# Attention rounds with probabilities in eight slots, one weighted sum for all heads, and k made after the second scores

## The chip, the core and the metric

One core of a Trainium2 chip runs the whole program. The metric is the device time of one execution in microseconds (us). TensorE (PE) has a matmul record and a weight-load record (PEld); VectorE is DVE, ScalarE is ACT, GpSimd is POOL, and SyncE (SP) issues the DMAs.

## What is computed

The input is `x` of 32 graphs with 256 nodes and 256 features each, and one adjacency matrix of 256 x 256 for all. Four layers follow one another, each with its residual and a normalisation over the features: `x = layernorm(x + layer(x))`. Layers 0 and 2 are a message passing and a graph attention of one head; the change doesn't touch them. Layers 1 and 3 are an attention of eight heads of width 32:

```python
q, k, v = (split_heads(h @ W.T + b) for W, b in ((Wq, bq), (Wk, bk), (Wv, bv)))
scores = einsum('bhqd,bhkd->bhqk', q, k) / sqrt(32)
attn   = softmax(where(adj == 0, -inf, scores), axis=-1)
out    = einsum('bhqk,bhkd->bhqd', attn, v)      # heads side by side, 256 wide
return out @ Wo.T + bo
```

## The kernel before, in words

The five engines run written-out programs of their own, and meet at semaphores only. Every layer goes over its 32 graphs in a pipeline: `step(g)` of an engine is one round, in which the engine does its share for graph g (`now`), for g + 1 (`after`), for g - 1 (`before`), for g - 2 and for g + 2. The rounds are written out at the two ends of a layer, and the middle is a loop of two rounds a turn (`run_layers`). There is no planner: within a round the order of the calls in `step` is the order of the engine, and an engine takes its instructions in that order.

For one graph of an attention layer the stages are these:

- x is transposed by TensorE (L400, four instructions) into PSUM bank X, and split by ScalarE (`xt_h`, L408) and VectorE (`xt_l`, L413) into a high and a low part, so that a product at full precision takes three passes. q, k, v and the output projection are twelve such matmuls each (L236). q goes through bank X; k, v and the output share bank PROJ.
- `scores` (L712) makes the scores of four heads at once, on row tiles of 32 of the array, into four banks. It is called twice a graph. The kernel lists 16 matmuls for a call.
- `masked_max` (L914, VectorE, two instructions a head) adds the mask, writes the scores into `probs` and the row maximum; `exps` (L841, ScalarE, two a head, each with a read of its sum) turns `probs` into exponentials.
- `transpose_probs` (L725, TensorE, four a head) transposes a head into PSUM bank PT. There is one such bank, so the transposition of a head waits until the head before it is copied out. The copy into `probs_t` is made by VectorE for even heads (`pt_even`, L922) and by ScalarE for odd heads (`pt_odd`, L849).
- `pv` (L740) is the weighted sum, on column tiles of 32, 16 listed matmuls for four heads. It is called twice a graph, for heads 0 to 3 and for 4 to 7.
- The sums of the exponentials are inverted (L927), spread (POOL, L647), transposed (L753) through bank X, copied (`recip_t`, L855) and multiplied into the weighted sum (`o_t`, L933); the product is split by ScalarE (`o_t_h`, L861) and POOL (`o_t_l`, L655), and projected. `y_sum` (L941), the statistics (L431, L439) and POOL's normalisation (L446 to L458) end the graph.

`probs` and `probs_t` have four slots, head h lies in slot h % 4. So head h + 4 can be written only when head h was transposed, and `pt_even` and `pt_odd` of a head wait for the weighted sum that read the slot (`pv_done`, two a graph).

The order of TensorE's round before: scores 0 to 3 of g; transposition of head 7 of g - 1; q of g + 1; weighted sum of heads 4 to 7 of g - 1; head 0; reciprocals of g - 1; first half of k; head 1; second half of k; head 2; scores 4 to 7; head 3; v; weighted sum of heads 0 to 3; head 4; x of g + 2; first half of the output of g - 1; head 5; second half; head 6. "T0" to "T7" stand below for the transpositions of the heads 0 to 7.

Of the kernel before, what the change touches and what calls it, by code (L numbers as in the profile page):

```python
# [20 lines left out]
P = 128  # L21
# [3 lines left out]
H = 8  # L25
# [77 lines left out]
def graph_layers_kernel(nc, x, adj, L0_W, L0_b, L1_Wq, L1_bq, L1_Wk, L1_bk, L1_Wv, L1_bv, L1_Wo, L1_bo,  # L103
# [3 lines left out]
    with ctx:  # L107
# [31 lines left out]
        probs = sb("probs", [P, 4, NT, N])  # L139
        probs_t = sb("probs_t", [P, 4, NT * N])  # L140
# [466 lines left out]
        class Attention(Layer):  # L607
# [30 lines left out]
            def gpsimd(self, pool):  # L638
# [33 lines left out]
            def tensor(self, pe):  # L672
# [44 lines left out]
                def transpose_probs(g, h):  # L717
# [5 lines left out]
                    for kt in range(NT):  # L723
                        for qt in range(NT):
                            last = nc.tensor.transpose(  # L725
                                ps[:, BANK_PT, kt * N + qt * P:kt * N + (qt + 1) * P],
                                probs[:, h % 4, qt, kt * P:(kt + 1) * P], ident[:])
                    last.then_inc(S["pt_ps"], 1)

                def pv(g, ot):  # L730

                    if ot == 0:
                        pe.wait_ge(S["v_ready"], g.count(1, 1))
                        wait(pe, S["o_ready"], g.count())
                    pe.wait_ge(S["pt_even"], g.count(H // 2, 2 * ot + 2))
                    pe.wait_ge(S["pt_odd"], g.count(H // 2, 2 * ot + 2))
                    for kt in range(NT):
                        for a in range(HG):
                            h = ot * HG + a
                            last = nc.tensor.matmul(ps[a * DH:(a + 1) * DH, BANK_O, ot * N:(ot + 1) * N],  # L740
                                                    v_sb[:, g.par, kt, h * DH:(h + 1) * DH],
                                                    probs_t[:, h % 4, kt * N:(kt + 1) * N],
                                                    start=(kt == 0), stop=(kt == NT - 1))
                    last.then_inc(S["pv_done"], 1)
# [27 lines left out]
                def step(g):  # L772
                    now, after, before = g.has(0), g.has(1), g.has(-1)
                    if now:
                        scores(g, 0)
                    if before:
                        transpose_probs(g + -1, 7)
                    if after:
                        q(g + 1)
                    if before:  # L780
                        pv(g + -1, 1)
                    if now:
                        transpose_probs(g, 0)
                    if before:
                        transpose_recip(g + -1)
                    if after:
                        k(g + 1, 0)
                    if now:
                        transpose_probs(g, 1)
                    if after:  # L790
                        k(g + 1, 1)
# [4 lines left out]
                    if after:  # L796
                        v(g + 1)
                    if now:
                        pv(g, 0)
                        transpose_probs(g, 4)  # L800
                    if g.has(2):
# [7 lines left out]
                    if now:  # L809
                        transpose_probs(g, 5)  # L810
                    if before:
                        project_out(g + -1, 1)
                    if now:
                        transpose_probs(g, 6)
                return step

            def scalar(self, act):
# [10 lines left out]
                def v_copy(g):  # L828
                    act.wait_ge(S["v_ps"], g.count(1, 1))
                    wait(act, S["pv_done"], g.count(2, -2))  # L830
# [4 lines left out]
                def exps(g, h):  # L835
# [3 lines left out]
                    for qt in range(NT):  # L839
                        j = NT * h + qt  # L840
                        last = nc.scalar.activation(probs[:, h % 4, qt, :], probs[:, h % 4, qt, :], ACT.Exp,  # L841
# [4 lines left out]
                def pt_odd(g, h):  # L846
                    act.wait_ge(S["pt_ps"], g.count(H, h + 1))
                    wait(act, S["pv_done"], g.count(2, h // HG))
                    nc.scalar.activation(probs_t[:, h % 4, :], ps[:, BANK_PT, :], ACT.Copy  # L849
# [13 lines left out]
                def step(g):  # L863
# [8 lines left out]
                    if now:  # L872
                        exps(g, 2)
                    if before:
                        recip_t_copy(g + -1)
                    if now:
                        exps(g, 3)
                        pt_odd(g, 1)
                    if before:
                        o_high(g + -1)  # L880
                    if now:
                        pt_odd(g, 3)
                        exps(g, 4)
                        exps(g, 5)
                    if after:
                        v_copy(g + 1)
                    if now:
                        exps(g, 6)
                    if g.has(2):
                        self.act_xt_high(act, g + 2, S["v_ps"])  # L890
                    if now:
                        exps(g, 7)
                        pt_odd(g, 5)
                return step

            def vector(self, dve):
# [10 lines left out]
                def masked_max(g, h):  # L907

                    dve.wait_ge(S["scores_ps"], g.count(2, h // HG + 1))
                    wait(dve, S["pt_ps"], g.count(H, h - 3))  # L910
                    part(dve)
                    for qt in range(NT):
                        j = NT * h + qt
                        last = nc.vector.tensor_tensor_reduce(  # L914
                            probs[:, h % 4, qt, :], ps[:, BANK_S + h % HG, qt * N:(qt + 1) * N],
# [3 lines left out]
                def pt_even(g, h):  # L919
                    dve.wait_ge(S["pt_ps"], g.count(H, h + 1))  # L920
                    wait(dve, S["pv_done"], g.count(2, h // HG))
                    nc.vector.tensor_copy(probs_t[:, h % 4, :], ps[:, BANK_PT, :]).then_inc(S["pt_even"], 1)  # L922
# [6 lines left out]
                def normalize_o(g):  # L929
                    dve.wait_ge(S["pv_done"], g.count(2, 2))  # L930
# [13 lines left out]
                def step(g):  # L944
                    now, after, before = g.has(0), g.has(1), g.has(-1)
                    if before:
                        pt_even(g + -1, 6)
                        recip_sums(g + -1)
                    if g.has(-2):
                        y_sum(g + -2)  # L950
                    if now:
                        masked_max(g, 0)
                        masked_max(g, 1)
                        masked_max(g, 2)
                        masked_max(g, 3)
                        pt_even(g, 0)
                    if before:
                        normalize_o(g + -1)
                    if after:
                        k_copy(g + 1)  # L960
                    if now:
                        pt_even(g, 2)
                    if g.has(-2):
                        self.dve_stats(dve, g + -2)
                    if now:
                        masked_max(g, 4)
                        masked_max(g, 5)
                        masked_max(g, 6)
                        masked_max(g, 7)
                        pt_even(g, 4)  # L970
# [296 lines left out]
```

## Time and profile before

| | |
|---|---|
| median of 3 runs | 1559.81 us (1558.37 to 1562.78) |
| profiled execution | 1558.92 us, span 1557.0 us |
| busy share of the span | PE 86%, PEld 70%, DVE 69%, ACT 66%, POOL 38% |
| mean granted clock of TensorE | 0.976 |
| chain that ended last, by engine | ACT 39%, PE 28%, DVE 15%, issue 14% |

The table is of one execution; the busy share is a mean over four layers. Of the 1557 us the two attention layers take about 575 us each (scores of the first graph at 192.87 us, last transposition of reciprocals at 764.62 us in layer 1). The chain is read backwards from the last instruction: at each step to what released it.

### The profile page before, as it was taken

How to read it: one execution, taken by the hardware profiler on the slowest of the kernel's cores; microseconds unless marked ns; L12 is line 12 of the kernel's file. 1: busy time of each engine (PE TensorE's matmuls, PEld its weight loads, DVE VectorE, ACT ScalarE, POOL GpSimd, SP SyncE). 2: the span in 40 equal slices, each digit the busy share in tenths (PEclk: the TensorE clock that was granted, in tenths of full speed). 3: DMA queues.
4: the chain of work that ended last, by engine and by line, in shares of the span. 5: the costliest groups of instructions: out<-in, count | busy, mean ns of one | idle time of the engine just before them, and what ended most of it. 6: DMA issues, size and time to landing. Idle time of an engine off the chain costs nothing.

```text
span 1557.0 us, 39679 instructions
## 1 busy us (share of the span) xinstructions
PE 1342.5 (86%) x11768; PEld 1095.0 (70%) x11768; DVE 1069.7 (69%) x3841; ACT 1032.7 (66%) x3187; POOL 588.5 (38%) x912
## 2 busy tenths in 40 slices
PE   6999788888888888888579996888888888888884
PEld 5888666766766767677479885677767676676663
DVE  5888566676766766667469995667667677676673
ACT  3444367677777776777458784676767767777773
POOL 3555413343433433334313333134434334343343
PEclk8999999999999999999779999999999999999998
DMA  4333200001000000000012221000010000100000
GB/s 133 106 116 108 87 15 29 29 28 40 27 27 27 27 35 32 27 27 20 35 61 103 108 98 71 22 29 28 28 40 27 27 27 27 40 27 27 27 21 28
DMA packets 50732, 71.68 MB, mean 46 GB/s; under 512 B 6000, under 2 KB 26096, under 8 KB 50672
## 3 DMA queue, kind: packets, MB, share of 16 engines
q1 hardware_dynamic: 50672, 70.93, 12.7%
q8 instruction: 31, 0.51, 0.1%
q14 instruction: 29, 0.24, 0.0%
HBM read 12.20 MB, written 8.39 MB: 13 GB/s over the span
## 4 chain that ended last, share of the span: by engine, by line
ACT 39%; PE 28%; DVE 15%; issue 14%; DMA 1%; POOL 1%; DVEq 1%; ACTq 1%; SPq 0%; POOLq 0%
ACT probs L841 26%; PE ps L236 12%; PE ps L725 8%; PE ps L712 6%; ACT probs_t L849 5%; DVE stats L431 3%; ACT q_sb L824 3%; DVE probs_t L922 2%; DVE probs L914 2%; ACT xt_h L408 2%; ACT v_sb L831 2%; ACT recip_t L855 1%; PE ps L400 1%; DVE probs L1115 1%; DVE mean_var L439 1%
## 5 line engine op out<-in xcount | busy, mean ns | idle before, releaser
L841 ACT ACTIVATE probs<-probs,neg_max 128x256 f32<-128x256 f32 x1024 | 507.8, 499 | 35.6 <-DVE neg_max L914 35.5
L725 PE MATMUL ps<-ident,probs 128*128 128x128 f32 x2048 | 326.9, 282 | 91.9 <-ACT probs_t L849 87.2
L914 DVE CUSTOM_DVE_ANT_0 probs<-ps,mask 128x256 f32<-128x256 f32 x1024 | 362.7, 420 | 24.5 <-PE ps L712 19.5
L725 PEld LDWEIGHTS ps<-ident,probs 128*128 128x128 f32 x2048 | 221.1, 141 | 211.4 <-ACT probs L841 137.6
L849 ACT ACTIVATE probs_t<-ps 128x512 f32<-128x512 f32 x256 | 151.1, 590 | 292.6 <-PE ps L725 292.6
L922 DVE COPY probs_t<-ps 128x512 f32<-128x512 f32 x256 | 177.0, 692 | 158.7 <-PE ps L725 154.8
L655 POOL TENSOR_TENSOR o_t_l<-o_t,o_t_h 128x512 fp32r<-128x512 f32 x64 | 81.4, 1272 | 333.5 <-ACT o_t_h L861 333.5
L841 ACT ACTIVATION_READ_ACCUMULATOR probs<-probs,neg_max 128x1 f32 x1024 | 195.5, 191 | 0.0
L647 POOL TENSOR_SCALAR recip_rep<-recip,defined 128x256 f32<-128x256 f32 x128 | 59.5, 475 | 316.8 <-DVE recip L927 316.8
L712 PE MATMUL ps<-k_sb,q_sb 32*128 32x256 f32 x2048 | 149.9, 407 | 19.2 <-issue 17.4
L458 POOL TENSOR_SCALAR y_out<-y_sb,mean_var,rstd 128x256 f32<-128x256 f32 x128 | 155.1, 1217 | 16.7 <-POOL rstd L450 16.7
L740 PE MATMUL ps<-probs_t,v_sb 128*32 128x256 f32 x2048 | 137.9, 387 | 4.7 <-ACT probs_t L849 4.7
L413 DVE TENSOR_TENSOR xt_l<-ps,xt_h 128x512 fp32r<-128x512 f32 x96 | 66.1, 688 | 105.4 <-ACT xt_h L408 105.4
L712 PEld LDWEIGHTS ps<-k_sb,q_sb 32*128 32x128 f32 x2048 | 94.5, 187 | 45.3 <-issue 42.5
L446 POOL TENSOR_SCALAR var_eps<-mean_var 128x2 f32<-128x2 f32 x128 | 24.5, 191 | 241.6 <-DVE mean_var L439 241.4
L933 DVE TENSOR_TENSOR o_t<-ps,recip_t 128x512 f32<-128x512 f32 x64 | 44.3, 692 | 76.2 <-ACT recip_t L855 69.7
L450 POOL TENSOR_TENSOR rstd<-var_eps,minus_half 128x2 f32<-128x2 f32 x128 | 90.9, 710 | 10.8 <-POOL var_eps L446 0.3
L492 POOL TENSOR_TENSOR x_res<-x_in,bias_o 128x256 f32 (+1 forms) x128 | 91.9, 739 | 7.2 <-DMA x_res<-y_out 7.2
L400 PE MATMUL ps<-ident,x_in 128*128 128x128 f32 x512 | 78.9, 278 | 16.1 <-DMA x_in<-x_res 12.4
L740 PEld LDWEIGHTS ps<-probs_t,v_sb 128*32 128x32 f32 x2048 | 54.1, 109 | 44.6 <-issue 6.5
L914 DVE DVE_READ_ACCUMULATOR2_ANT neg_max<- 128x1 f32 x1024 | 85.2, 83 | 0.0
L903 DVE TENSOR_SCALAR k_sb<-ps,bias_k 128x256 f32<-128x256 f32 x128 | 56.0, 479 | 36.2 <-PE ps L236 36.2
(181 smaller groups left out, 3396.4 us busy)
## 6 DMA issues: line engine op xcount, KB each, us to landing
x_res<-y_out SPq DMA_DIRECT2D x96, 256.0 KB, 2.3
x_in<-x_res SPq DMA_DIRECT2D x96, 256.0 KB, 2.3
x_in<-in_x SPq DMA_DIRECT2D x32, 256.0 KB, 2.7
out_y<-y_out SPq DMA_DIRECT2D x32, 256.0 KB, 2.2
x_res<-in_L_gnn_W SPq DMA_DIRECT2D x3, 256.0 KB, 5.2
x_res<-in_L_gnn_Wq SPq DMA_DIRECT2D x2, 256.0 KB, 4.6
x_res<-in_L_gnn_Wk SPq DMA_DIRECT2D x2, 256.0 KB, 4.9
x_res<-in_L_gnn_Wv SPq DMA_DIRECT2D x2, 256.0 KB, 5.1
```

The lines of the kernel that those rows point to most:

```text
L236: last = nc.tensor.matmul(pe_out, st[a], mv[b], start=(i == 0), stop=(i == n - 1))
L400: last = nc.tensor.transpose(ps[:, BANK_X, dt * N + nt * P:dt * N + (nt + 1) * P], x_in[:, g.par, nt * D + dt * P:nt * D + (dt + 1) * P], ...
L450: nc.gpsimd.tensor_tensor(rstd[:], var_eps[:], minus_half[:], ALU.pow).then_inc(self.s["rstd_ready"], 1)
L458: last = nc.gpsimd.tensor_scalar(y_out[:, g.par, nt * D:(nt + 1) * D], self.y(g)[:, nt, :], mean_var[:, nt, 0:1], rstd[:, nt:nt + 1], ALU. ...
L492: last = nc.gpsimd.tensor_tensor(self.x_of(g, slice(nt, nt + 1)), x_in[:, g.par, s], const[nt], ALU.add)
L712: last = nc.tensor.matmul(ps[:, BANK_S + a, qt * N:(qt + 1) * N], q_sb[head, g.par, ot, qt * P:(qt + 1) * P], k_sb[head, g.par, ot, :], st ...
L725: last = nc.tensor.transpose(ps[:, BANK_PT, kt * N + qt * P:kt * N + (qt + 1) * P], probs[:, h % 4, qt, kt * P:(kt + 1) * P], ident[:])
L740: last = nc.tensor.matmul(ps[a * DH:(a + 1) * DH, BANK_O, ot * N:(ot + 1) * N], v_sb[:, g.par, kt, h * DH:(h + 1) * DH], probs_t[:, h % 4, ...
L841: last = nc.scalar.activation(probs[:, h % 4, qt, :], probs[:, h % 4, qt, :], ACT.Exp, bias=neg_max[:, g.par, j:j + 1], scale=-1.0, accum_ ...
L849: nc.scalar.activation(probs_t[:, h % 4, :], ps[:, BANK_PT, :], ACT.Copy).then_inc(S["pt_odd"], 1)
L914: last = nc.vector.tensor_tensor_reduce(probs[:, h % 4, qt, :], ps[:, BANK_S + h % HG, qt * N:(qt + 1) * N], mask[:, qt, :], -SCALE, HIGHE ...
L922: nc.vector.tensor_copy(probs_t[:, h % 4, :], ps[:, BANK_PT, :]).then_inc(S["pt_even"], 1)
```

## The change

`probs` and `probs_t` get eight slots. `pv` sums all eight heads of a graph in one go, and is called one round later, after T0 of the next graph. The scores of heads 0 to 3 of a graph are made at the end of the round before, ahead of T6; T7 of a graph is the last thing of its own round. k of g + 1 is made in one piece after the second scores and T3, and v after T4 and the transposition of x. The output projection is in one piece between T6 and T7. The orders of ScalarE, VectorE and POOL follow.

```diff
-        probs = sb("probs", [P, 4, NT, N])
-        probs_t = sb("probs_t", [P, 4, NT * N])
+        probs = sb("probs", [P, H, NT, N])
+        probs_t = sb("probs_t", [P, H, NT * N])
...
     POOL's step:
-                    if g.has(-1):
-                        o_low(g + -1)
                     if g.has(-2):
                         self.pool_rstd(pool, g + -2)
                         self.pool_normalize(pool, g + -2)
+                    if g.has(-1):
+                        o_low(g + -1)
...
-                def pv(g, ot):
-
-                    if ot == 0:
-                        pe.wait_ge(S["v_ready"], g.count(1, 1))
-                        wait(pe, S["o_ready"], g.count())
-                    pe.wait_ge(S["pt_even"], g.count(H // 2, 2 * ot + 2))
-                    pe.wait_ge(S["pt_odd"], g.count(H // 2, 2 * ot + 2))
-                    for kt in range(NT):
+                def pv(g):
+
+                    pe.wait_ge(S["v_ready"], g.count(1, 1))
+                    wait(pe, S["o_ready"], g.count())
+                    pe.wait_ge(S["pt_even"], g.count(H // 2, H // 2))
+                    pe.wait_ge(S["pt_odd"], g.count(H // 2, H // 2))
+                    for ot in range(DT):
+                        for kt in range(NT):
...
     TensorE's step, as it is after:
+                    if g.is_number(0):
                         scores(g, 0)
                     if after:
                         q(g + 1)
                     if now:
                         transpose_probs(g, 0)
                     if before:
+                        pv(g + -1)
+                    if now:
+                        transpose_probs(g, 1)
+                    if before:
                         transpose_recip(g + -1)
                     if now:
                         transpose_probs(g, 2)
                         scores(g, 1)
                         transpose_probs(g, 3)
                     if after:
+                        k(g + 1, 0)
+                        k(g + 1, 1)
+                    if now:
                         transpose_probs(g, 4)
                     if g.has(2):
...
                         self.pe_transpose_x(pe, g + 2)
+                    if after:
+                        v(g + 1)
+                    if now:
+                        transpose_probs(g, 5)
+                    if after and not g.is_number(-1):
+                        scores(g + 1, 0)
+                    if now:
+                        transpose_probs(g, 6)
                     if before:
                         project_out(g + -1, 0)
                         project_out(g + -1, 1)
                     if now:
+                        transpose_probs(g, 7)
...
     ScalarE (pt_odd) and VectorE (pt_even, masked_max):
-                    wait(act, S["pv_done"], g.count(2, h // HG))
+                    wait(act, S["pv_done"], g.count())
...
-                    wait(dve, S["pv_done"], g.count(2, h // HG))
+                    wait(dve, S["pv_done"], g.count())
...
-                    wait(dve, S["pt_ps"], g.count(H, h - 3))
+                    wait(dve, S["pt_ps"], g.count(H, h - 7))
```

The order of ScalarE's round after: copy of head 7 of g - 1; exponentials 0, 1; q; exponentials 2; copy of head 1; `recip_t`; exponentials 3; `o_t_h`; copy of head 3; exponentials 4, 5, 6; v; `xt_h`; copy of head 5; exponentials 7. The order of VectorE's: reciprocals of g - 1; maximum 0; `y_sum`; maxima 1, 2; copy of head 0; maximum 3; statistics; `o_t`; copy of head 2; maxima 4, 5, 6; k; copy of head 4; maximum 7; `xt_l`; copy of head 6.

## Rows read from the trace of the kernel before

**Rows 1.** The page: busy time and share of each engine, number of instructions.

```profile
PE 1342.5 (86%) x11768; PEld 1095.0 (70%) x11768; DVE 1069.7 (69%) x3841; ACT 1032.7 (66%) x3187; POOL 588.5 (38%) x912
```

**Rows 2.** Timeline of POOL (start us, duration us): starts 17 and 1 rounds apart.

```profile
380.15 1.27 POOL L655 TENSOR_TENSOR o_t_l<-o_t,o_t_h 128x512 fp32r<-128x512 f32 x1 [5.28 <-ACT o_t_h L861]
...
682.33 1.27 POOL L655 TENSOR_TENSOR o_t_l<-o_t,o_t_h 128x512 fp32r<-128x512 f32 x1 [5.16 <-ACT o_t_h L861]
...
700.25 1.27 POOL L655 TENSOR_TENSOR o_t_l<-o_t,o_t_h 128x512 fp32r<-128x512 f32 x1 [5.28 <-ACT o_t_h L861]
```

**Rows 3.** Timeline of PE in one round of layer 1; in brackets the idle time before.

```profile
566.39 0.63 PE L725 MATMUL ps<-ident,probs 128*128 128x128 f32 x4 [0.83 <-ACT probs_t L849]
566.95 1.15 PE L712 MATMUL ps<-k_sb,q_sb 32*128 32x256 f32 x16
568.03 0.66 PE L725 MATMUL ps<-ident,probs 128*128 128x128 f32 x4
568.44 0.36 PE L236 MATMUL ps<-xt_h,w1q_h 128*128 128x256 f32 x1
568.64 0.28 PE L236 MATMUL ps<-xt_l,w1q_h 128*128 128x256 f32 x1
568.76 0.29 PE L236 MATMUL ps<-xt_h,w1q_l 128*128 128x256 f32 x1
...
570.05 1.07 PE L740 MATMUL ps<-probs_t,v_sb 128*32 128x256 f32 x16
571.05 0.66 PE L725 MATMUL ps<-ident,probs 128*128 128x128 f32 x4
572.05 0.66 PE L753 MATMUL ps<-ident,recip_rep 128*128 128x128 f32 x4 [0.35 <-ACT q_sb L824]
572.47 0.37 PE L236 MATMUL ps<-xt_h,w1k_h 128*128 128x256 f32 x1
...
573.27 0.60 PE L725 MATMUL ps<-ident,probs 128*128 128x128 f32 x4
573.63 0.37 PE L236 MATMUL ps<-xt_h,w1k_h 128*128 128x256 f32 x1
```

**Rows 4.** Timeline of ACT in the same round.

```profile
562.75 0.57 ACT L831 ACTIVATE v_sb<-ps 128x512 f32<-128x512 f32 x1
...
565.67 0.58 ACT L849 ACTIVATE probs_t<-ps 128x512 f32<-128x512 f32 x1
568.72 0.60 ACT L849 ACTIVATE probs_t<-ps 128x512 f32<-128x512 f32 x1 [2.47 <-PE ps L725]
569.22 0.50 ACT L841 ACTIVATE probs<-probs,neg_max 128x256 f32<-128x256 f32 x1
...
570.20 0.50 ACT L841 ACTIVATE probs<-probs,neg_max 128x256 f32<-128x256 f32 x1
```

**Rows 5.** Timeline of DVE in the same round.

```profile
575.74 0.69 DVE L922 COPY probs_t<-ps 128x512 f32<-128x512 f32 x1
576.35 0.74 DVE L431 BATCH_NORM_STATS2 stats<-y_sb 128x6 f32<-128x256 f32 x2
...
577.59 0.42 DVE L914 CUSTOM_DVE_ANT_0 probs<-ps,mask 128x256 f32<-128x256 f32 x1
...
578.29 0.42 DVE L914 CUSTOM_DVE_ANT_0 probs<-ps,mask 128x256 f32<-128x256 f32 x1
```

**Rows 6.** Timeline of ACT in layer 1's first round: last sum of head 0.

```profile
197.06 0.19 ACT L841 ACTIVATION_READ_ACCUMULATOR probs<-probs,neg_max 128x1 f32 x1
```

**Rows 7.** Timeline of PE there: head 0 transposed.

```profile
197.31 0.66 PE L725 MATMUL ps<-ident,probs 128*128 128x128 f32 x4 [0.18 <-ACT probs L841]
```

**Rows 8.** Timeline of POOL: normalisation.

```profile
578.97 2.42 POOL L458 TENSOR_SCALAR y_out<-y_sb,mean_var,rstd 128x256 f32<-128x256 f32 x2 [0.24 <-POOL rstd L450]
```

**Rows 9.** Stretch late in layer 1's first round: us, busy us by engine, PEclk, DMA share, GB/s.

```profile
205.00:209.90 4.90, 2.94 (x31) 1.77 (x29) 2.73 (x10) 4.85 (x17) 0.00 (x0) 0.99 0.00 0
```

**Rows 10.** Timeline of PE just after it: scores.

```profile
211.01 2.09 PE L712 MATMUL ps<-k_sb,q_sb 32*128 32x256 f32 x16
```

More of the change, by code:

```diff
@@ L726, in transpose_probs @@
                                 ps[:, BANK_PT, kt * N + qt * P:kt * N + (qt + 1) * P],
-                                probs[:, h % 4, qt, kt * P:(kt + 1) * P], ident[:])
+                                probs[:, h, qt, kt * P:(kt + 1) * P], ident[:])
                     last.then_inc(S["pt_ps"], 1)
-                def pv(g, ot):
-                    if ot == 0:
-                        pe.wait_ge(S["v_ready"], g.count(1, 1))
-                        wait(pe, S["o_ready"], g.count())
-                    pe.wait_ge(S["pt_even"], g.count(H // 2, 2 * ot + 2))
-                    pe.wait_ge(S["pt_odd"], g.count(H // 2, 2 * ot + 2))
-                    for kt in range(NT):
[L738 to L743, printed above, removed]
+                def pv(g):
[5 more added lines that the diff above has]
+                        for kt in range(NT):
+                            for a in range(HG):
+                                h = ot * HG + a
+                                last = nc.tensor.matmul(ps[a * DH:(a + 1) * DH, BANK_O, ot * N:(ot + 1) * N],
+                                                        v_sb[:, g.par, kt, h * DH:(h + 1) * DH],
+                                                        probs_t[:, h, kt * N:(kt + 1) * N],
+                                                        start=(kt == 0), stop=(kt == NT - 1))
                     last.then_inc(S["pv_done"], 1)
@@ L829, in v_copy @@
                     act.wait_ge(S["v_ps"], g.count(1, 1))
-                    wait(act, S["pv_done"], g.count(2, -2))
+                    wait(act, S["pv_done"], g.count(1, -1))
                     nc.scalar.activation(v_sb[:, g.par, :, :],
@@ L840, in exps @@
                         j = NT * h + qt
-                        last = nc.scalar.activation(probs[:, h % 4, qt, :], probs[:, h % 4, qt, :], ACT.Exp,
+                        last = nc.scalar.activation(probs[:, h, qt, :], probs[:, h, qt, :], ACT.Exp,
                                                     bias=neg_max[:, g.par, j:j + 1], scale=-1.0,
@@ L884, in step @@
                         exps(g, 5)
+                        exps(g, 6)
                     if after:
                         v_copy(g + 1)
-                    if now:
-                        exps(g, 6)
                     if g.has(2):
@@ L929, in normalize_o @@
                 def normalize_o(g):
-                    dve.wait_ge(S["pv_done"], g.count(2, 2))
+                    dve.wait_ge(S["pv_done"], g.count(1, 1))
                     dve.wait_ge(S["recip_t_ready"], g.count(1, 1))
@@ L951, in step @@
                     if now:
[L952 removed]
                         masked_max(g, 1)
                         masked_max(g, 2)
+                        pt_even(g, 0)
                         masked_max(g, 3)
[L956 removed]
+                    if g.has(-2):
+                        self.dve_stats(dve, g + -2)
                     if before:
                         normalize_o(g + -1)
+                    if now:
+                        pt_even(g, 2)
+                        masked_max(g, 4)
+                        masked_max(g, 5)
+                        masked_max(g, 6)
                     if after:
@@ L961, in step @@
                     if now:
[L962 to L968, printed above, removed]
+                        pt_even(g, 4)
                         masked_max(g, 7)
-                        pt_even(g, 4)
                     if g.has(2):
                         self.dve_xt_low(dve, g + 2)
+                    if now:
+                        pt_even(g, 6)
                 return step
```

29 lines of the change are left out of this document (7 added, 22 removed).

## The prediction

> **What bounds the kernel now.** I read the page first, then the chain of waits, then each engine's timeline over two rounds. The page has PE at 86% [rows 1], an average over four layers. The attention layers hold most of the span, and there PE is not full. One pair of starts gives the pace: 380.15 to 700.25 is 18 rounds, 17.78 us each; the last of them is 17.92 long, so the others of each pair of rounds are about 17.65 [rows 2]. Inside a round, PE stands 0.83 us before T6 and 0.35 before the reciprocals [rows 3], and ACT 2.47 before its copy of head 7 [rows 4]. Neither is full; they hand work to each other. The handing over is a loop in time: VectorE copies head 2, then takes 1.24 us for the statistics (576.35 to the next head's maximum at 577.59, [rows 5]), and only then makes the maximum of head 4; ScalarE then does the exponentials 4 to 7, v and `xt_h` without a pause (v at 562.75, copy of head 5 at 565.67, [rows 4]), PE gets T6 0.14 us after that copy ends at 566.25, and scores, T7, copy of head 7, exponentials 0 and 1, q and so on follow. So the round ends where ScalarE's queue is through, and the statistics stand on the way.
>
> **The unit costs.** All are starts to starts, unless "ends" is said. T after a wait and before scores 0.56 (566.39 to 566.95); T before a projection 0.36 (573.27 to 573.63); reciprocals before a projection 0.42; scores 1.08; first matmul of a projection 0.20 and each further one 0.12, so twelve take 0.20 + 11 x 0.12 = 1.52; sixteen of the weighted sum 1.00 (570.05 to 571.05) and 1.07 until they end; T ends 0.60 to 0.66 after its start; ACT starts 0.03 after that (568.69 to 568.72) [rows 3, 4]. ACT: copy of a head 0.50, ends after 0.60; exponentials of a head 0.98 (569.22 to 570.20), last sum read 1.08 after the start; v and `xt_h` 0.48 each (from v at 562.75 to the copy at 565.67 are 2.92, less the exponentials of two heads, 1.96) [rows 4]. DVE: copy 0.61, ends after 0.69; statistics 1.24; maximum 0.70 [rows 5]. PE starts 0.14 after a copy's end, and 0.06 after a head's last sum: 197.06 + 0.19 = 197.25 to 197.31 [rows 6, 7]. VectorE's copy is taken to release PE after 0.14 too.
>
> **The change part by part.** PE's own work stays the same in instructions. It changes neighbours: two halves of the output, and of k, become whole (each saves 0.08, the dearer first matmul), and one of two weighted sums goes, with its change of the array's shape. That change costs 0.21 - 0.12 = 0.09 before a sum: q's last matmul would be at 569.84 (568.44 + 0.20 + 10 x 0.12), the sum starts at 570.05 [rows 3]. Together about 0.3 us a round, but worth something only where PE ends last.
>
> The Trainium skill says (TensorEngine Tiling (Array Packing), Key Properties) that changing the tiling mode drains TensorE. By it the round loses two of eight drains. The rows' 0.09 is the price seen on one side of one of them.
>
> Now the new round, from q's start at 0, going by what each instruction waits for. T7 of g - 1 started at -0.36 and ends 0.24. ACT copies head 7 from 0.27, starts exponentials 0 at 0.77 and ends 1.85. q takes PE to 1.52, so **T0** is at 1.91 (wait 0.39). Weighted sum at 2.41 (T before another shape: 0.50, between the 0.41 and 0.56 seen), ends 4.48 (1.07 + 1.00). Here is the new wait: with head 0's copy now behind `pv_done` of the whole graph, VectorE starts it at 4.51, ends 5.20, **T1** is at 5.34. PE stands 0.93. Queued behind it are the reciprocals, T2 and the scores. T1 ends 5.97, ACT copies head 1 from 6.00 to 6.60, then `recip_t` from 6.50 to 7.09, VectorE makes `o_t` from 7.12 (maximum 3 and the statistics come before: 5.12 + 0.70 + 1.24 = 7.06, just hidden), then copies head 2 from 7.73 to 8.42. T2 at 6.74, scores 7.30 to 8.38. **T3** 8.56, ends 9.19; copy of head 3 at 9.22; exponentials 4 from 9.72, read at 10.80; the maximum of head 4 is there by 9.3. **T4** 10.86 (k was through at 8.92 + 1.52 = 10.44, PE waits 0.42). x at 11.36, v at 11.78; k's copy ends about 11.6, so v isn't held. v's last matmul ends 11.78 + 1.40 + 0.28 = 13.46; ACT: v 13.50, `xt_h` 13.98, copy of head 5 14.46 to 15.04. PE: T5 13.30, scores 13.80 to 14.88, **T6** 15.18 (wait 0.30). Output 15.60 (0.42) for 1.52, T7 at 17.12, next q at 17.48. Exponentials 7 are read by 16.04 and head 6 copied by 16.6: neither holds T7.
>
> The statistics left the path; what is late next is PE itself and the one PT bank: PE stands 0.39 + 0.93 + about 0.46 before T2 + 0.18 + 0.42 + 0.30 = 2.7 of 17.5 us.
>
> **The turn of the loop.** Before, every second round is longer by 0.27, since the loop turns in it [rows 2]. Now the turn falls between T7 and q: PE's share is covered by the 0.39 before T0, ACT's falls on the copy of head 7, which is on the path. The nearest row is one hand-over between engines, 0.06 to 0.14; I take 0.09 every second round, 0.05 a round (ends 0 and 0.27). Round: 17.53.
>
> **Edits at no cost.** POOL now normalises first: VectorE's aggregate is there at about 7.0, and before it took 3.8 from there to the end of the normalisation (maximum at 577.59 [rows 5] to 581.39 [rows 8]), then `o_t_l` 1.27 [rows 2], done by 12.2, wanted at 15.60. If that cover went, the output would wait for it. The store and the load on SP keep their order; x is wanted at 11.36, its load is freed by the transposition a round before. Eight slots take away the wait of the maxima; they add only memory. The halves of k, which lay beside the copies of heads 0 and 1, now lie beside head 3's copy and the exponentials of head 4; that is in the sum.
>
> **Sum.** 17.78 - 17.53 = 0.25 a round. In each attention layer 29 rounds have the full pattern: 58 x 0.25 = 14.5. Ends of the layers: the last weighted sum has 16 matmuls more behind the last T7 (+1.0 each layer), and the first round saves about as much because T7 no longer follows the next scores and q: 0, with -3 and +3 as ends. The profiled execution took 1558.92, so 1544.4; the median is 0.89 above the profiled execution, so **1545 us**.
>
> **Bounds.** Low end: T before the output 0.36 as before a flowing projection and T before another shape 0.41 twice, turn free: 0.29 less, 58 x 0.29 = 17 us: 1528. High end: PE released by the exponentials after 0.14 (two places, +0.16), T6 before the output 0.56 (+0.14), T0 and T4 with 0.56 (+0.12), the turn at 0.27 every second round (+0.08): 0.50 a round, 29 us: 1574. I take the middle values because each is from a row of the same pair of engines.
>
> **Rivals.**
> *No gain (A).* The chain above binds at nearly every edge, so small prices don't hide. If half of the high ends hold, the round is 17.78 and the time 1560, or 1557 to 1564. For it: the many tight edges, the new 0.93 before T1. Against: each edge is priced by its own row.
> *The clock falls (B), slower.* PE's waits now lie close together: from 4.48 to 8.56 it stands 0.86 + about 0.3 + 0.18, after 0.39 before T0. In the first round PE was busy 2.94 of 4.90 us at a granted clock of 0.99 [rows 9], and right after, scores took 2.09 in place of 1.15 [rows 10, 3], that is 1.2 GHz for 2.4. In the new round the same stretch has PE busy some 3 of 4.1 us, clearly more than there, so I hold it unlikely. Were a fall to come, it costs some 1.4 us (scores 0.94, a T 0.46 by half speed); it decides from one round in six (0.25 / 1.4). At one in three: +0.47 - 0.25, 13 us slower: 1573.
> The Trainium skill warns of just this (TensorE: Matmul & The Clock Gate, A second HAM failure mode): short idles of TensorE between groups of matmuls make its clock swing. The trace of the steady rounds bears it out nowhere: 0.83 and 0.35 idle and scores still at 1.15. By it the time would be B's.
> *Three times the gain (C).* If 32 matmuls in one go overlapped better than two times 16, by 0.5 us, head 0's copy and all behind it would come sooner: round 17.03, 0.75 shorter than before, 58 x 0.75 = 44 us, time 1516. Against: the same form takes 1.00 for 16 in the rows, with nothing of a start in it.
>
> **How the numbers follow.** Forecast 0.66, A 0.18, B 0.11, C 0.05. Within 0.3% (4.7 us), about what a measurement of this kernel can tell from no change, lies most of A and little of the forecast. Faster: 0.66 x 0.94 + 0.03 + 0.05 = 0.70; slower: 0.11 + 0.03 = 0.14; same 0.16. The range 1529 to 1564 holds the forecast with its own ends and A, and leaves out C and B.
>
> **What would show it.** The round from one `o_t_l` to the next at 17.4 to 17.6; PE idle about 0.9 before T1, the largest, released by VectorE's copy of head 0; 0.4 before T0 and T4, released by the exponentials; 0.3 before T6, released by ACT's copy of head 5; statistics in VectorE's idle time with no one waiting; scores 1.15 everywhere. Scores of 2 us or a mean clock under 0.97 would be B. The forecast is wrong if T1's wait is far from 0.9, if T6 waits for something else than head 5's copy, or if PE waits before the output.

## The result and the profile after

The kernel after takes 1546.13 us (median of four runs, 1544.57 to 1547.42). The kernel before, run beside it, takes 1561.04. The ratio is 0.9906, with a 95% interval from 0.9887 to 0.9924: faster by 0.8 to 1.1%, with 1545 forecast. The profiled execution has a span of 1544.7 us, 12.3 less than before.

The page of the kernel after, busy time and share of each engine, and the engines' shares of the chain that ended last:

```profile
PE 1325.7 (86%) x11768; PEld 1100.4 (71%) x11768; DVE 1058.6 (69%) x3841; ACT 1040.9 (67%) x3187; POOL 588.3 (38%) x912
...
PE 53%; issue 16%; ACT 13%; DVE 13%; DMA 1%; ACTq 1%; DVEq 1%; SPq 1%; POOL 1%; POOLq 0%
```

The first line hardly differs from [rows 1]. The second is another: ACT had 39% of the chain before and PE 28%. The work is the same, but ScalarE's queue no longer carries the round.

TensorE's timeline after (start us, duration us, ..., idle before and what released it), one round in layer 1; q's twelve matmuls and those of the other projections are represented by their first:

```profile
580.34 0.36 PE L236 MATMUL ps<-xt_h,w1q_h 128*128 128x256 f32 x1
...
582.41 0.65 PE L725 MATMUL ps<-ident,probs 128*128 128x128 f32 x4 [0.40 <-ACT probs L840]
582.99 1.93 PE L740 MATMUL ps<-probs_t,v_sb 128*32 128x256 f32 x32
585.74 0.66 PE L725 MATMUL ps<-ident,probs 128*128 128x128 f32 x4 [0.81 <-DVE probs_t L920]
586.24 0.60 PE L753 MATMUL ps<-ident,recip_rep 128*128 128x128 f32 x4
587.18 0.63 PE L725 MATMUL ps<-ident,probs 128*128 128x128 f32 x4 [0.34 <-ACT probs_t L848]
587.74 1.15 PE L712 MATMUL ps<-k_sb,q_sb 32*128 32x256 f32 x16
589.07 0.66 PE L725 MATMUL ps<-ident,probs 128*128 128x128 f32 x4 [0.19 <-DVE probs_t L920]
...
591.39 0.65 PE L725 MATMUL ps<-ident,probs 128*128 128x128 f32 x4 [0.22 <-ACT probs L840]
...
594.28 1.15 PE L712 MATMUL ps<-k_sb,q_sb 32*128 32x256 f32 x16
595.67 0.63 PE L725 MATMUL ps<-ident,probs 128*128 128x128 f32 x4 [0.24 <-ACT probs_t L848]
...
597.90 0.36 PE L236 MATMUL ps<-xt_h,w1q_h 128*128 128x256 f32 x1
```

From q to q it is 17.56, and the round behind it 17.48 (the next q starts at 615.38). Over the pairs of rounds the pace is 17.525; before it was 17.785 by the same reading. The waits that [rows 3] show before T6 (0.83) and the reciprocals (0.35) have gone, the first down to 0.24. The largest now is 0.81 before T1, released by VectorE's copy of head 0.

VectorE's timeline after, in the same round:

```profile
585.00 0.69 DVE L920 COPY probs_t<-ps 128x512 f32<-128x512 f32 x1 [2.50 <-PE ps L740]
...
586.29 0.75 DVE L431 BATCH_NORM_STATS2 stats<-y_sb 128x6 f32<-128x256 f32 x2
...
587.73 0.69 DVE L931 TENSOR_TENSOR o_t<-ps,recip_t 128x512 f32<-128x512 f32 x1 [0.27 <-ACT recip_t L854]
```

The copy of head 0 stands 2.50 us for the weighted sum (the sum ends at 582.99 + 1.93 = 584.92). The statistics, which in [rows 5] stood behind the copy of head 2 and ahead of maximum 4, are over before `recip_t` is there: 0.27 us of idle time is left behind them.

The view of waits of the kernel after (us in total, times, longest) shows that the new one is in every round:

```profile
DVE probs_t L920 <- PE ps L740: 157.4, 62, 2.9
PE ps L725 <- DVE probs_t L920: 63.0, 94, 1.0
```

### The profile page after: what moved, and what is told of

Read it like the earlier page. It is cut to its first block, busy times and chain, and to the rows that moved or that the text cites. A ratio compares the mean times of both kernels' runs of the same rounds, so it can differ in the third digit from the quotient of the medians.

```text
span 1544.7 us, 39583 instructions
## 1 busy us (share of the span) xinstructions
PE 1325.7 (86%) x11768; PEld 1100.4 (71%) x11768; DVE 1058.6 (69%) x3841; ACT 1040.9 (67%) x3187; POOL 588.3 (38%) x912
## 4 chain that ended last, share of the span: by engine, by line
PE 53%; issue 16%; ACT 13%; DVE 13%; DMA 1%; ACTq 1%; DVEq 1%; SPq 1%; POOL 1%; POOLq 0%
PE ps L236 25%; PE ps L725 16%; PE ps L740 8%; ACT probs L840 6%; DVE probs_t L920 6%; ACT probs_t L848 4%; PE ps L400 3%; ACT recip_t L854 2%; DVE probs L1115 1%; DVE stats L431 1%; DVE probs_t L1124 1%; DVE probs_t L1170 1%; ACT xt_h L408 1%; PE ps L1041 1%; PE ps L712 1%
## 5 line engine op out<-in xcount | busy, mean ns | idle before, releaser
L912 DVE CUSTOM_DVE_ANT_0 probs<-ps,mask 128x256 f32<-128x256 f32 x1024 | 373.8, 417 | 35.0 <-PE ps L712 30.1
L840 ACT ACTIVATION_READ_ACCUMULATOR probs<-probs,neg_max 128x1 f32 x1024 | 199.1, 194 | 0.0
L740 PE MATMUL ps<-probs_t,v_sb 128*32 128x256 f32 x2048 | 125.5, 386 | 1.6 <-ACT probs_t L848 1.6
L492 POOL TENSOR_TENSOR x_res<-x_in,bias_o 128x256 f32 (+1 forms) x128 | 91.8, 739 | 7.2 <-DMA x_res<-y_out 7.2
L740 PEld LDWEIGHTS ps<-probs_t,v_sb 128*32 128x32 f32 x2048 | 60.8, 110 | 46.0 <-issue 13.7
L408 ACT ACTIVATE xt_h<-ps 128x512 fp32r<-128x512 f32 x96 | 57.0, 594 | 31.0 <-PE ps L400 30.3
L477 ACT ACTIVATE y_out<-probs_t,shift,rstd 128x256 f32<-128x256 f32 x128 | 69.2, 588 | 8.4 <-POOL shift L469 8.4
```

Source lines behind the costliest of these rows:

```text
L492: last = nc.gpsimd.tensor_tensor(self.x_of(g, slice(nt, nt + 1)), x_in[:, g.par, s], const[nt], ALU.add)
L840: last = nc.scalar.activation(probs[:, h, qt, :], probs[:, h, qt, :], ACT.Exp, bias=neg_max[:, g.par, j:j + 1], scale=-1.0, accum_out=sums ...
L912: last = nc.vector.tensor_tensor_reduce(probs[:, h, qt, :], ps[:, BANK_S + h % HG, qt * N:(qt + 1) * N], mask[:, qt, :], -SCALE, HIGHEST, ...
```

## The experiments

The theory that the runs test has two halves. The gain comes from the statistics, which left the path of ScalarE's exponentials 4. The price is T1's wait: all eight heads are summed in one go, and head 0's copy has to wait for it. The rivals: the eight slots themselves bring the gain; the waits don't matter, since another engine ends the round; the pace is set at the turn of the loop. Each ratio is against the kernel before, with its 95% interval; "round" is the mean of a pair of rounds from q to q on PE.

**The statistics put back** (`stats_back`), in the kernel after:

```diff
-                    if g.has(-2):
-                        self.dve_stats(dve, g + -2)
                     if before:
                         normalize_o(g + -1)
                     if now:
                         pt_even(g, 2)
+                    if g.has(-2):
+                        self.dve_stats(dve, g + -2)
+                    if now:
                         masked_max(g, 4)
```

> The changed kernel with VectorE's statistics put back to where they stood before: after the copy of head 2 and ahead of the maximum of head 4. Theory (the gain came from taking the statistics off the way to the exponentials of head 4): maximum 4 ends about 10.4 instead of 9.3 after q's start, exponentials 4 start 0.65 later, k's copy holds v for 0.2 to 0.3 more; round 18.2 to 18.4, time 1585 to 1600, slower than the kernel before. Rival (the gain came from TensorE's neighbours, fewer changes of the array's shape and whole projections): the round stays at 17.5 to 17.6 and the time at 1546 to 1550.

Measured: 1608.70 us, ratio 1.0317 [1.029, 1.0344], round 18.445. VectorE, ScalarE and PE in that kernel, and below them a line of its view of waits:

```profile
586.31 0.68 DVE L920 COPY probs_t<-ps 128x512 f32<-128x512 f32 x1
586.90 0.74 DVE L431 BATCH_NORM_STATS2 stats<-y_sb 128x6 f32<-128x256 f32 x2
...
588.15 0.42 DVE L912 CUSTOM_DVE_ANT_0 probs<-ps,mask 128x256 f32<-128x256 f32 x1
...
588.97 0.51 ACT L840 ACTIVATE probs<-probs,neg_max 128x256 f32<-128x256 f32 x1 [0.63 <-DVE neg_max L912]
...
590.11 0.66 PE L725 MATMUL ps<-ident,probs 128*128 128x128 f32 x4 [0.98 <-ACT probs L840]
```

```profile
ACT probs L840 <- DVE neg_max L912: 49.1, 62, 5.7
```

The chain is to be read downwards: the maximum of head 4 comes 1.84 us after the copy of head 2 (586.31 to 588.15), ScalarE stands 0.63 for it, and T4 waits 0.98 where it was 0.22. In the kernel after, the same line of the view has 2 waits in place of 62. T4 comes 0.70 later, and v, which now also stands for k's copy, another 0.20. One move of 1.24 us of work costs 0.92 a round (18.445, where 18.2 to 18.4 was expected). It is more than the whole change had brought; without it the rest of the change makes the kernel slower.

**The statistics alone moved, in the kernel before** (`before_stats_early`):

```diff
                         pt_even(g, 0)
+                    if g.has(-2):
+                        self.dve_stats(dve, g + -2)
                     if before:
                         normalize_o(g + -1)
...
                         pt_even(g, 2)
-                    if g.has(-2):
-                        self.dve_stats(dve, g + -2)
```

> The kernel before, with one thing of the change: VectorE's statistics ahead of o_t instead of behind the copy of head 2. Theory: maximum 4 comes 0.78 sooner, exponentials 4 then start where the copy of head 3 ends, 0.5 sooner (577.9 instead of 578.41 in the round read); round 17.28 instead of 17.78, 58 x 0.5 = 29 us, time about 1531, faster than the whole change. Rival (the chain has a twin of the same length through q and the reciprocals): round 17.6 to 17.8, time 1550 to 1560.

Measured: 1530.68 us, ratio 0.9811 [0.9787, 0.9834], round 17.25. Its view of waits has `ACT probs L841 <- DVE neg_max L914` three times in place of 62:

```profile
ACT probs L841 <- DVE neg_max L914: 11.6, 3, 5.7
```

So one call moved by a few lines brings twice what the whole change does. By difference, the rest of the change gives half of it back.

**Eight slots alone** (`before_eight_slots`): the kernel before with `probs` and `probs_t` of eight slots and the waits that go with them.

> The kernel before, with probs and probs_t in eight slots and the waits that this makes possible (maxima behind the transposition of the graph before, copies behind the weighted sum of the same half of the graph before), no order changed. Theory: no one stood at those waits, so nothing moves: round 17.78, time 1558 to 1562. Rival (slots were what the waits of ScalarE and VectorE for PE came from): a round shorter by 0.2 or more, time under 1550.

Measured: 1563.39 us, ratio 1.001 [0.9995, 1.0024], round 17.82. That rival falls.

**Head 0 with a slot for each parity** (`head0_two_slots`), in the kernel after: head 0 of odd graphs lies in a ninth slot, and its copy waits for the sum of two graphs before.

```diff
-        probs_t = sb("probs_t", [P, H, NT * N])
+        probs_t = sb("probs_t", [P, H + 1, NT * N])
...
-                    wait(dve, S["pv_done"], g.count())
-                    nc.vector.tensor_copy(probs_t[:, h, :], ps[:, BANK_PT, :])
+                    wait(dve, S["pv_done"], g.count(1, -1) if h == 0 else g.count())
+                    nc.vector.tensor_copy(probs_t[:, slot(g, h), :], ps[:, BANK_PT, :])
```

> The changed kernel, with head 0's transposed probabilities in a slot of their own for odd graphs (probs_t has nine slots), so that VectorE's copy of head 0 no longer waits for the weighted sum of the graph before. Theory (the round is one chain through T1, and T1 waits for the copy behind the sum): PE's 0.81 idle before T1 goes, T1 starts with the end of the sum's issue at about 4.45 us after q's start instead of 5.24 to 5.40, everything behind it comes 0.8 to 0.9 sooner, the round falls from 17.52 to about 16.7, time about 1498 (1490 to 1508). Rival (the wait is covered by another one of the same length, ScalarE's queue or the statistics): T1 comes sooner, but T2, T3 or T6 wait longer by as much; round 17.3 to 17.5, time 1535 to 1546.

Measured: 1489.08 us, ratio 0.9546 [0.9521, 0.957], round 16.64. PE and VectorE in that kernel:

```profile
563.17 0.65 PE L729 MATMUL ps<-ident,probs 128*128 128x128 f32 x4 [0.40 <-ACT probs L844]
563.76 1.93 PE L744 MATMUL ps<-probs_t,v_sb 128*32 128x256 f32 x32
565.62 0.66 PE L729 MATMUL ps<-ident,probs 128*128 128x128 f32 x4
...
563.96 0.69 DVE L924 COPY probs_t<-ps 128x512 f32<-128x512 f32 x1 [0.70 <-PE ps L729]
```

The copy starts 0.79 us after T0 and lies beside the sum; T1 follows the sum with no idle time. The round loses 0.89, a little more than the 0.81 that the profile printed before T1.

**The sum in two again** (`sum_in_two`), in the kernel after: heads 4 to 7 of g - 1 after T0, heads 0 to 3 of g ahead of T6, with the waits of two `pv_done` a graph.

```diff
                     if before:
-                        pv(g + -1)
+                        pv(g + -1, 1)
...
                         scores(g + 1, 0)
                     if now:
+                        pv(g, 0)
                         transpose_probs(g, 6)
```

> The changed kernel with the weighted sum in two again: heads 4 to 7 of the graph before behind T0, heads 0 to 3 in their own round ahead of T6; the copies wait for the sum of their own half. Theory (one sum for all is what holds T1): the copy of head 0 no longer waits for a sum, T1 starts about 3.5 us after q instead of 5.2 to 5.4, T6 waits no longer but follows the half sum; the round falls to 16.6 to 16.8 in spite of two more changes of the array's shape, time 1490 to 1505. Rival (one sum in one go is what brings the gain): slower than the changed kernel, 1550 or more.

Measured: 1488.31 us, ratio 0.954 [0.9524, 0.9556], round 16.62. PE in that kernel:

```profile
564.80 1.07 PE L740 MATMUL ps<-probs_t,v_sb 128*32 128x256 f32 x16
565.81 0.66 PE L725 MATMUL ps<-ident,probs 128*128 128x128 f32 x4
...
575.57 1.07 PE L740 MATMUL ps<-probs_t,v_sb 128*32 128x256 f32 x16
576.57 0.66 PE L725 MATMUL ps<-ident,probs 128*128 128x128 f32 x4
```

It is the same gain by another way, with no slot beyond the eight. The second sum costs no more here (16.62 against 16.64), as it also fills the wait that stood before T6. What counts is that no copy stands behind the sum of its own slot.

**Exponentials of head 0 early** (`exps_early_alone`), in the kernel after, for the second wait, the one before T0. The maximum of head 0 of g + 1 is taken ahead of the copy of head 6, its exponentials after those of head 7, ahead of the copy of head 7.

```diff
     ScalarE's step:
+                    if g.is_number(0):
+                        exps(g, 0)
                     if before:
                         pt_odd(g + -1, 7)
                     if now:
-                        exps(g, 0)
                         exps(g, 1)
...
                         exps(g, 7)
+                    if after and not g.is_number(-1):
+                        exps(g + 1, 0)
```

> The changed kernel with only the maximum and the exponentials of the next graph's head 0 made early (ahead of the copies of heads 6 and 7), head 0 in one slot. Theory (T0's wait and T1's wait are two links of one chain, and each adds its own): PE's wait of 0.24 to 0.40 before T0 goes, the waits behind it keep their length, the round falls from 17.52 to 17.15 to 17.2, time 1523 to 1527; with the 57 us of the second slot for head 0 it then adds up to head0_exps_early's 1454 only if they help each other by some 12 us. Rival (T1's wait swallows it, since the copy of head 0 waits for the sum anyway): 1540 or more.

Measured: 1513.59 us, ratio 0.9695 [0.9676, 0.9715], round 16.99: 0.53 a round against the 0.35 to 0.4 expected. PE in that kernel, from q to T1:

```profile
585.59 0.36 PE L236 MATMUL ps<-xt_h,w1q_h 128*128 128x256 f32 x1
...
587.11 0.60 PE L725 MATMUL ps<-ident,probs 128*128 128x128 f32 x4
587.64 1.93 PE L740 MATMUL ps<-probs_t,v_sb 128*32 128x256 f32 x32
590.39 0.66 PE L725 MATMUL ps<-ident,probs 128*128 128x128 f32 x4 [0.81 <-DVE probs_t L923]
```

T0 now stands 1.52 behind q, where in the kernel after it stood 2.07 and 1.91 (582.41 - 580.34, and 1.91 in the next round): 0.55 and 0.39. The idle time printed, 0.40 and 0.24, is counted from the modelled end of q's last matmul and hides 0.15 of it, since a T that needn't wait starts before that end. That makes 0.47 a round; another 0.05 lies in the step from T0 to the sum, 0.53 where it was 0.58 and 0.59. T1's wait stays as it was.

**Both** (`head0_exps_early`):

> The kernel with two slots for head 0, and the next link cut as well: the maximum of head 0 of the next graph ahead of VectorE's copy of head 6, its exponentials ahead of ScalarE's copy of head 7. Theory (before T0 PE waits 0.24 to 0.40 for exponentials that stand behind that copy): T0 starts when q is through, the round falls from 16.64 to about 16.3, time 1468 to 1475. Rival (the earlier maximum delays the copy of head 6, and T7 waits for it): round 16.6 or more, time 1485 to 1492.

Measured: 1454.34 us, ratio 0.9316 [0.93, 0.9331], round 16.115. It is the best of the kernels, 6.8% under the one before, and faster than the 1468 to 1475 expected, which had counted the wait before T0 as printed. PE is busy for 90% of its span. PE from T0 to T1:

```profile
565.74 0.60 PE L729 MATMUL ps<-ident,probs 128*128 128x128 f32 x4
566.27 1.93 PE L744 MATMUL ps<-probs_t,v_sb 128*32 128x256 f32 x32
568.14 0.66 PE L729 MATMUL ps<-ident,probs 128*128 128x128 f32 x4
```

The two edits bring 57.0 and 32.5 us alone and 91.8 together: neither hides the other, so each is a link of its own in one chain.

**Four rounds a turn** (`four_rounds_a_turn`), in the kernel after. The prediction had a term for the turn of the loop; half as many turns was to measure it.

```diff
-        with eng.Fori(0, (B - HEAD - 2) // 2) as t:
-            step(Graph(t + HEAD // 2, 0))
-            step(Graph(t + HEAD // 2, 1))
+        with eng.Fori(0, (B - HEAD - 2) // 4) as t:
+            for r in range(4):
+                step(Graph(t * 2 + (HEAD // 2 + r // 2), r % 2))
```

> The changed kernel with four rounds in a turn of the loop instead of two, nothing else. It asks where the 0.34 us come from by which every second round is longer (17.69 against 17.36), where 0.09 was forecast. Theory (the turn of the loop itself): three rounds of four at 17.36, one at 17.69; of the 48 rounds in loops 12 lose 0.33, some 4 us, time about 1542. Rival (it is the round of the odd graph, whatever the loop does, for example its register values): every second round stays at 17.69 and the time at 1546.

Measured: 1575.61 us, ratio 1.0098 [1.0081, 1.0114]. Neither expectation held. In layer 1, three rounds of a turn take 17.48 to 17.56, about as before, but the one behind the turn takes 19.5 to 22.1. VectorE and PE at such a turn, and the scores behind another one:

```profile
445.58 0.25 DVE L925 RECIPROCAL recip<-sums 128x16 f32<-128x16 f32 x1 [2.40 <-issue]
...
448.08 0.65 PE L725 MATMUL ps<-ident,probs 128*128 128x128 f32 x4 [2.35 <-ACT probs L840]
...
380.81 1.71 PE L712 MATMUL ps<-k_sb,q_sb 32*128 32x256 f32 x16
```

VectorE stands 2.40 us with nothing that it waits for, and PE stands 2.35 before T0. Three of the five turns cost 2.0 to 2.2. In the other two, 4.4 and 4.6, the granted clock fell as well: after PE had been busy 2.99 of 5.60 us (369.40 to 375.00) it was 0.52 over the next 5 us, and the scores took 1.71 in place of 1.15. In the third part of the page, the queue `q14 instruction` carries 88 packets and 0.71 MB:

```profile
q14 instruction: 88, 0.71, 0.1%
```

With two rounds a turn the page has

```profile
q14 instruction: 29, 0.24, 0.0%
```

Between 400 and 700 us, in the middle of layer 1's loop, the kernel with two rounds a turn has no instruction packet at all, the one with four has 21. So the longer body is loaded anew as the loop turns, and the shorter one is not. The Trainium skill says (Runtime: NRT & Kernel Launch, Instruction fetch mechanics) that a taken branch to a target outside the window held in the instruction buffer forces a fetch before the engine goes on. The trace agrees with it in the packets (21 against none) and in the 2.40 us of idle time at the turn.

**The same on the best kernel** (`head0_exps_early_four`):

> The kernel head0_exps_early with four rounds in a turn of the loop. With two slots for head 0 every second round is longer by 0.54. Theory (the turn): 12 of 48 rounds lose some 0.4 to 0.5, 5 us less than head0_exps_early, about 1466. Rival (odd graphs): no difference.

Measured: 1482.73 us, ratio 0.9495 [0.948, 0.9511], 28.4 slower than with two rounds a turn (29.5 in the kernel after). About 1466 was expected, so this misses too. In layer 1 the rounds inside a turn stay at 16.04 to 16.16. The price hangs on the body, not on what ends the round.

**POOL's order undone** (`pool_order_undone`), in the kernel after: `o_low` ahead of `pool_rstd` and `pool_normalize` again, the edit that the prediction put at nothing.

> The changed kernel with POOL's old order: o_t_l ahead of the normalisation of the graph before. The forecast put this edit at nothing, as o_t_l is done 3 us before the output wants it. Theory: time unchanged, 1544 to 1548. Rival (the later o_t_l costs at the layers' ends, where no other work hides it, or the order matters to the normalisation): 2 us or more of difference.

Measured: 1551.98 us, ratio 0.9946 [0.9929, 0.9964], 5.9 slower than the kernel after. The round is 17.53, the same. The difference lies at the ends of the two layers of eight heads. From layer 1's last q to layer 3's first it is 232.2 us, in the kernel after 228.2; from layer 3's last q to the end 56.6 and 53.2. POOL and SP between layer 1 and layer 2, without the edit:

```profile
763.78 2.42 POOL L458 TENSOR_SCALAR y_out<-y_sb,mean_var,rstd 128x256 f32<-128x256 f32 x2 [0.24 <-POOL rstd L450]
...
766.90 1.16 SPq L382 DMA_DIRECT2D x_in<-x_res  x2
```

and in the kernel after:

```profile
758.67 2.43 POOL L458 TENSOR_SCALAR y_out<-y_sb,mean_var,rstd 128x256 f32<-128x256 f32 x2 [0.24 <-POOL rstd L450]
...
761.79 1.16 SPq L382 DMA_DIRECT2D x_in<-x_res  x2
```

The normalisation of graph 30 no longer stands behind the last round's `o_t_l`. The store, and the load of layer 2 behind it on SP, come 5.11 us sooner. At the end of layer 3 the last `y_sb` (L939) stands 5.98 us for that normalisation without the edit; in the kernel after it waits for PE instead and starts at 1536.34, not 1541.95.

## Why the prediction was right, and which steps weren't

**The round, link by link.** From q's start, forecast against measured in two rounds (q at 580.34 and at 597.90):

| link | forecast | measured |
|---|---|---|
| T0 | 1.91 | 2.07, 1.91 |
| weighted sum starts; ends | 2.41; 4.48 | 2.65, 2.50; 4.58, 4.43 |
| copy of head 0 | 4.51 | 4.66, 4.50 |
| T1 | 5.34 | 5.40, 5.24 |
| `o_t` | 7.12 | 7.39, 7.20 |
| T3 | 8.56 | 8.73, 8.54 |
| T4 | 10.86 | 11.05, 10.86 |
| T6 | 15.18 | 15.33, 15.24 |
| next q | 17.48 | 17.56, 17.48 |

Every wait is where it was put, released by the engine that was named. Three prices were off and mostly cancel: the step from T0 to the sum took 0.58 and 0.59, not 0.50 (the prediction's upper bound was 0.56); the sum took 1.93, not 2.07; and VectorE's copy releases PE after 0.05 (585.69 to 585.74), where 0.14 was carried over from ScalarE's. The new wait before T1, forecast at 0.93, is printed as 0.81; removed by `head0_two_slots` it gave 0.89. The waits before T0 and T4, forecast at 0.39 and 0.42, are printed as 0.24 and 0.23 where both start just when they were forecast to: the forecast counts from the end of issue, the profile from the modelled end of q or k. One bound was stated too narrow: 1529 to 1564 is said to hold the forecast with its own ends, and the high end is 1574.

**The statistics.** That they stood on the path was the reading of [rows 4, 5]. The two runs that move them, one in each kernel, show it: +0.92 and -0.535 a round. The prediction said what would be late next, and T1's wait and T0's were it.

**The turn of the loop.** This step was a guess, and its size was too large. It read 0.27 every second round off POOL's `o_t_l` [rows 2], laid all of it on the turn, and carried 0.09 into the new round, a price taken from a hand-over and not from a turn. In the kernel before, PE shows part of the 0.27 at the turn itself. T6 and the scores where the loop turns:

```profile
584.03 0.63 PE L725 MATMUL ps<-ident,probs 128*128 128x128 f32 x4 [0.83 <-ACT probs_t L849]
584.76 1.15 PE L712 MATMUL ps<-k_sb,q_sb 32*128 32x256 f32 x16
```

The step takes 0.73, and 0.56 in [rows 3], where the loop doesn't turn: 0.17 for the turn. Another 0.12 lies between q and the reciprocals of the round behind it (3.73 against 3.61), and no run shows whether the turn causes it. From q to q the two delays fall into different rounds, which then look alike (17.80 and 17.77); from T6 to T6 they fall into one (17.64 and 17.93). So a price can't be read from how the rounds alternate at one point.

In the kernel after, T0 stands 0.16 later behind a turn (2.07 against 1.91), and the round is 0.08 longer. But in `four_rounds_a_turn` the third round of a turn, with no turn ahead of it, has T0 at 1.99 and takes 17.54 as well. By that the turn itself is left with about 0.02 of the round's 0.08, where 0.09 was forecast. That it did no harm is luck: 0.05 a round is too small to show in the time.

**POOL's order at no cost.** This step failed too. The cover in the steady round was as said. But the prediction looked at the round alone, and the edit is worth 5.9 us by the run, won where the two layers run out.

**The ends of the layers, 0 with -3 to +3.** Measured they came to about +3: the span fell by 12.3, where 58 rounds of 0.26 make 15.1. The forecast's own sum hid two things of opposite sign. One is the 5.9 won by POOL's order. The other, by difference, is some 9 us lost. Most of it lies where the layers run out: from the last q to the last matmul of the output it takes 47.0 us in layer 1 (720.51 to 767.52) where it took 42.5 (728.35 to 770.85), and 44.4 in layer 3 (1491.46 to 1535.89) where it took 41.6 (1505.72 to 1547.29). Part of it is seen in the last round. The last two transpositions of head 7 in layer 3 are 17.56 apart (1508.32 to 1525.88), before 15.74: 1.8 lost, beside the longer sum behind T7, for which 1.0 was forecast. With no q, k, v and scores to fill it, the round leaves PE idle, and the granted clock falls. PE's timeline of the last round after:

```profile
1519.65 0.66 PE L725 MATMUL ps<-ident,probs 128*128 128x128 f32 x4 [1.67 <-ACT probs L840]
...
1522.59 1.09 PE L725 MATMUL ps<-ident,probs 128*128 128x128 f32 x4 [0.78 <-ACT probs_t L848]
```

and its windows there (stretch us, length, busy us of PE, PEld, DVE, ACT, POOL with instructions, granted clock, DMA share, GB/s):

```profile
1519.00:1523.00 4.00, 1.69 (x10) 1.28 (x11) 1.98 (x9) 3.72 (x16) 1.82 (x2) 0.91 0.20 68
1523.00:1526.00 3.00, 3.00 (x18) 3.00 (x17) 0.85 (x2) 0.42 (x2) 0.94 (x2) 0.55 0.00 0
```

In the kernel before, the last round of layer 3 keeps the high level:

```profile
1532.00:1538.00 6.00, 4.17 (x40) 3.03 (x32) 3.30 (x15) 4.47 (x17) 2.77 (x3) 1.00 0.13 45
```

There half of the output lay between the waits; now all of it stands behind T6, after PE was busy for 1.69 of 4 us, and most of it runs at 1.2 instead of 2.4 GHz (granted clock 0.55 over the stretch, 0.41 for a matmul of 0.28). In layer 1 the last sum fell into such a stretch: 3.64 in place of 1.93.

```profile
756.92 3.64 PE L740 MATMUL ps<-probs_t,v_sb 128*32 128x256 f32 x32 [0.78 <-ACT probs_t L848]
```

But there the kernel before had a slow stretch too, in which a sum of 16 took 1.94 in place of 1.07:

```profile
755.26 1.94 PE L740 MATMUL ps<-probs_t,v_sb 128*32 128x256 f32 x16 [0.78 <-ACT probs_t L849]
```

So the low clock is not new at the ends of the layers, and how much of the 9 us it accounts for was not taken apart by runs.

**The rivals.** A (no gain) fell with the ratio's interval. Its reason, that small prices don't hide, is right: the edges are tight, but the prices off ran both ways. B, the falling clock, is not to be seen in the steady rounds: scores take 1.15 throughout, beside waits of 0.40, 0.81 and 0.34 in 5 us. In these layers the scores are slow only in first and last rounds, and in both kernels. At the ends, where the prediction hadn't looked, the kernel after has a low stretch in layer 3 that the one before doesn't have. The warning of the Trainium skill (TensorE: Matmul & The Clock Gate, A second HAM failure mode), that short idles between groups of matmuls make the clock swing, is not borne out by the steady rounds of this kernel: the scores stay at 1.15. C fell: 32 matmuls in one go take 1.93 and two times 16 take 1.00 and 1.07, which is 0.14 and not 0.5.

## What to carry to other kernels

Write one round down as a chain of hand-overs and ask of each piece of bookkeeping work whether it can stand where its engine is idle anyway: one call moved was worth 30 us here. When consumers are joined, the first buffer that they free is held longest, so it is the first to be given a slot of its own; a ninth slot brought 57 us. Price an edit at the ends of the pipeline as well as in the round, and before making a loop's body longer, look at the instruction queues of the page.

## What wasn't expected of the hardware

- In layer 1 a loop of four rounds a turn loses 2.0 to 4.6 us at each turn, with three times the packets on one instruction queue over the kernel (29 to 88). The upper figures hold a fall of the clock, too.
- A copy of VectorE releases TensorE after 0.05 us, one of ScalarE after 0.14 (587.04 to 587.18), though both fill 128x512.
- The change of array shape between a transposition and the weighted sum took 0.53 to 0.59 from start to start, against 0.35 to 0.42 ahead of a projection. Ahead of the transposition of x, with no change of shape, it takes 0.49 (591.39 to 591.88), so not all of the difference is the shape's.
